# A two-layer graph network: one edge tile in every thirteenth round fetched row by row by SyncE

**Profile.** One profiled execution on the slowest core, in us unless ns is written; L12 is line 12 of the kernel. 1 busy time (PEld: TensorE's weight loads), 2 busy tenths in 40 slices (PEclk: granted clock), 3 DMA queues, 4 the chain that ended last, 5 costly groups with the idle time before them and its releaser, 6 DMA issues.

```text
span 2847.5 us, 47925 instructions
## 1 busy us (share of the span) xinstructions
PE 2440.1 (86%) x15058; PEld 2180.4 (77%) x15058; DVE 1315.2 (46%) x3451; ACT 1443.6 (51%) x3299; POOL 2093.9 (74%) x2168
## 2 busy tenths in 40 slices
PE   2888999999999985778798888898899788788889
PEld 1788889998888874567687777787788777777778
DVE  7866666766677632332322435233422233333332
ACT  7767555555444324545454555545544444444443
POOL 4777777777777777777777777777777777777775
PEclk8578999999999997889899999999999899999989
DMA  8444444444444436433333333333333444344443
GB/s 249 124 117 120 119 122 126 130 127 121 130 129 126 123 105 207 119 107 104 105 107 108 112 109 111 110 106 108 108 107 109 115 117 117 113 117 117 120 117 88
DMA packets 162833, 343.52 MB, mean 121 GB/s; under 512 B 39755, under 2 KB 92937, under 8 KB 162578
## 3 DMA queue, kind: packets, MB, share of 16 engines
q0 software_dynamic: 103296, 281.95, 34.8%
q1 hardware_dynamic: 58604, 56.08, 6.2%
q10 hardware_dynamic: 678, 2.40, 0.3%
HBM read 313.00 MB, written 27.27 MB: 119 GB/s over the span
## 4 chain that ended last, share of the span: by engine, by line
POOL 39%; PE 33%; issue 15%; DVE 6%; ACT 3%; DVEq 2%; DMA 2%; SPq 0%; ACTq 0%
POOL rows L845 39%; PE psum L1946 8%; PE psum L1986 6%; PE psum L1820 5%; PE psum L1833 4%; PE psum L1867 4%; PE psum L1804 1%; DMA rows<-h_rows,src_idx 1%; PE psum L1796 1%; DVE big L1620 1%; PE psum L1974 1%; DVE e_keys L1385 1%; DVEq L1599 1%; ACT big L1049 1%; PE psum L1896 1%
## 5 line engine op out<-in xcount | busy, mean ns | idle before, releaser
L845 POOL DMA_INDIRECT rows<-h_rows,src_idx x2150 | 2062.1, 959 | 694.8 <-issue 642.7
L1946 PE MATMUL psum<-onehot,rows 128*128 128x128 f32 x5484 | 844.1, 300 | 263.2 <-DMA rows<-h_rows,src_idx 203.7
L1946 PEld LDWEIGHTS psum<-onehot,rows 128*128 128x128 f32 x5484 | 793.5, 212 | 343.9 <-DMA rows<-h_rows,src_idx 228.2
L1003 ACT ACTIVATE onehot<-iota_p,typed 128x128 f32<-128x128 f32 x1376 | 420.4, 388 | 445.2 <-PE psum L1946 445.1
L1620 DVE TENSOR_TENSOR big<-big,psum 128x256 f32 x789 | 332.1, 421 | 623.2 <-PE psum L1946 493.4
L1867 PEld LDWEIGHTS psum<-onehot,rows 128*128 128x128 f32 x3116 | 491.6, 210 | 45.5 <-DMA rows<-h_rows,src_idx 15.5
L1867 PE MATMUL psum<-onehot,rows 128*128 128x80 f32 x3116 | 483.6, 284 | 13.0 <-DMA rows<-h_rows,src_idx 12.1
L1820 PE MATMUL psum<-big 128*128 128x256 f32 x1372 | 395.4, 388 | 6.1 <-DVE big L1412 6.1
L1986 PE MATMUL psum<-store,big 128*128 128x256 f32 x1568 | 346.4, 379 | 0.0
L958 ACT ACTIVATE e_node<-e_far,one 128x512 f16<-128x512 f16 x244 | 176.1, 722 | 331.5 <-PE psum L1804 196.6
L1986 PEld LDWEIGHTS psum<-store,big 128*128 128x128 f32 x1568 | 297.9, 190 | 40.5
(11 more groups left out here) (185 smaller groups left out, 1589.4 us busy)
## 6 DMA issues: line engine op xcount, KB each, us to landing
rows<-h_rows,src_idx POOLq DMA_INDIRECT x2150, 2.8
h_rows<-h SPq DMA_DIRECT2D x49, 128.0 KB
rest_rows<-x SPq DMA_DIRECT2D x49, 128.0 KB
w<-rest_rows SPq DMA_DIRECT2D x49, 128.0 KB, 3.0
rows<-in_x_dram SPq DMA_DIRECT2D x12, 512.0 KB, 9.5
h_rows<-big SPq DMA_DIRECT2D x12, 512.0 KB, 5.1
x_in<-in_x_dram SPq DMA_DIRECT2D x48, 128.0 KB
out_dram<-w SPq DMA_DIRECT2D x48, 128.0 KB, 1.9
```

The lines of the kernel that those rows point to most:

```text
L845: pool.indirect_dma_start(out=rows[:, b, k], out_offset=None, in_=table, in_offset=bass.IndirectOffsetOnAxis(ap=of[:, k:k + 1], axis=0),). ...
L1003: last = nc.scalar.activation(onehot[:, seq % 2, k], iota_p[:], ACT.Square, bias=typed[:, order1[r], k:k + 1], scale=-1.0)
L1946: mm = nc.tensor.matmul(of[:, c * P:(c + 1) * P], rows[:, b, k, c * P:(c + 1) * P], onehot[:, seq % 2, k], start=first_one, stop=last_one)
```

**Starting point.**

- median of three runs: 2851.84 us (2850.49 to 2852.89)
- the profiled execution: 2849.26 us
- its span: 2847.5 us
- TensorE matmul busy: 2440.1 us (86%)
- GpSimd busy: 2093.9 us (74%)
- ScalarE busy: 1443.6 us (51%)
- VectorE busy: 1315.2 us (46%)
- mean granted TensorE clock: 0.923 of full speed
- chain that ended last, by engine: POOL 39%, PE 33%, issue 15%, DVE 6%

**Reference program.**

```python
edge_index = jnp.stack([src, dst])
h = jnp.maximum(_layernorm(x, axis=-1), 0.0)
agg = segment_sum(h[src], dst, num_segments=N_NODES)          # layer 0
x = x + relu(((1.0 + eps[0]) * h + agg) @ W1 + b1) @ W2 + b2
h = jnp.maximum(_layernorm(x, axis=-1), 0.0)
hx = jnp.einsum('ni,rio->rno', h, weight)                     # layer 1
msg = hx[edge_type, src]
agg = segment_sum(msg, dst, num_segments=N_NODES)
x = x + agg * ALPHA ** 0.5 + h_bias + (h @ loop_weight) * (1.0 - ALPHA) ** 0.5
```

**Change tried.** In rounds 13, 26, ... 143 of the second layer (eleven rounds) GpSimd gathers seven tiles instead of eight. SyncE fetches the eighth into a buffer of its own, `far`: it loads the tile's 128 source indices into one partition, then for each row reads an index into a register and issues a transfer of that one row from `h1_rows`. The 128 rows are spread over twelve steps, one before each of the twelve rounds' output work; the first step of a tile waits until the former such tile has been used by TensorE. TensorE waits for all 128 rows before the matmuls of that tile.

```diff
--- before.py
+++ after.py
@@ -375,6 +375,19 @@
             return []
         return [n for n, c, _, _, last_one in typed_part(r, q) if c == C - 1 and last_one]
 
+
+    APART = 13
+    FAR = list(range(APART, NR1 - 2 * APART, APART))
+
+    def far_bin(i):
+
+        tile = order1[FAR[i]] * KT + KT - 1
+        return next(n for n, (a, z) in enumerate(type_bins) if a <= tile < z)
+
+    def gathered(seq):
+
+        return tiles_of(group_of(seq)) - (1 if seq >= NR and seq - NR in FAR else 0)
+
     def tiles_of(g):
         return WHOLE + 1 if g == NG - 1 else KT
 
@@ -383,7 +396,7 @@
 
     def rows_count(seq):
 
-        return 16 * sum(tiles_of(group_of(n)) for n in range(seq % SLOTS, seq + 1, SLOTS) if n != NR - 1)
+        return 16 * sum(gathered(n) for n in range(seq % SLOTS, seq + 1, SLOTS) if n != NR - 1)
 
     h0_rows = nc.dram_tensor("h0_rows", (NT * P, D), F32, kind="Internal").ap()
     msg_rows = nc.dram_tensor("msg_rows", (NT * P, R * D), F32, kind="Internal").ap()
@@ -452,6 +465,8 @@
         h1 = sb("h1", [P, D])
         more = sb("more", [P, 3, D])
         stage = sb("stage", [P, D])
+        far = sb("far", [P, D])
+        far_i = sb("far_i", [1, P], I32)
 
         hot = store[:, 0:C * HOTW].rearrange("p (c n) -> p c n", c=C)
         ring = store[:, C * HOTW:C * (HOTW + RING + SLACK)].rearrange("p (c n) -> p c n", c=C)
@@ -595,6 +610,8 @@
         s_evac = sem("s_evac")
         s_dense = sem("s_dense")
         s_staged = sem("s_staged")
+        s_far_i = sem("s_far_i")
+        s_fetched = sem("s_fetched")
         s_dturn = sem("s_dturn")
         s_super = sem("s_super")
         s_cleared = sem("s_cleared")
@@ -757,7 +774,27 @@
                              ).then_inc(s_resident, 16)
             load_final(0)
             load_final(1)
-            for n, f in enumerate(final_order):
+            def fetch(r):
+
+                i, step = divmod(r, APART)
+                if i >= len(FAR) or step >= APART - 1:
+                    return
+                if step == 0:
+                    if i >= 1:
+                        sp.wait_ge(s_bin, far_bin(i - 1) + 1)
+                    first_edge = (order1[FAR[i]] * KT + KT - 1) * P
+                    sp.dma_start(far_i[:], src[first_edge:first_edge + P].rearrange("(o p) -> o p", o=1)
+                                 ).then_inc(s_far_i, 16)
+                    sp.wait_ge(s_far_i, 16 * (i + 1))
+                for p in range(P * step // (APART - 1), P * (step + 1) // (APART - 1)):
+                    row = sp.value_load(far_i[0:1, p:p + 1], min_val=0, max_val=NT * P - 1)
+                    sp.dma_start(far[p:p + 1, :], h1_rows[bass.ds(row, 1), :]).then_inc(s_fetched, 16)
+
+            for r in range(ROUNDS1):
+                fetch(r)
+                if r not in finals:
+                    continue
+                n, f = final_no[finals[r]], finals[r]
                 sp.wait_ge(s_out, n + 1)
                 if f < NT - 1:
                     sp.dma_start(tile_of(out, f), out_sb[n % 2]).then_inc(s_outst[n % 2], 16)
@@ -841,7 +878,7 @@
                     pool.wait_ge(s_group, former + 1)
                 elif former >= NR:
                     pool.wait_ge(s_bin, first_bin[former - NR + 1])
-                for k in range(tiles_of(g)):
+                for k in range(gathered(seq)):
                     pool.indirect_dma_start(
                         out=rows[:, b, k], out_offset=None, in_=table,
                         in_offset=bass.IndirectOffsetOnAxis(ap=of[:, k:k + 1], axis=0),
@@ -1943,7 +1980,11 @@
                         if n == LAST_BIN:
                             pe.wait_ge(s_binned, n - 2)
                     of = bank[LAST_BANKS[c] if n == LAST_BIN else bin_bank[n]]
-                    mm = nc.tensor.matmul(of[:, c * P:(c + 1) * P], rows[:, b, k, c * P:(c + 1) * P],
+                    tile = rows[:, b, k]
+                    if r in FAR and k == KT - 1:
+                        tile = far
+                        pe.wait_ge(s_fetched, 16 * P * (FAR.index(r) + 1))
+                    mm = nc.tensor.matmul(of[:, c * P:(c + 1) * P], tile[:, c * P:(c + 1) * P],
                                           onehot[:, seq % 2, k], start=first_one, stop=last_one)
                     if c == C - 1 and last_one:
                         mm.then_inc(s_bin, 1)
```

**Predicted.** SyncE's row-by-row fetch was taken as the bound: from 1175 us, eleven cycles of 162 us to 2957 us, 260 us of gathers to 3217 us and a 79 us tail gave 3296 us, stated as 3290 us, range 3090 to 3480.

**After the run.** New time over old: 1.1615, so slower.

| | before | with the change |
|---|---|---|
| median of four runs | 2851.16 us (2842.37 to 2852.89) | 3305.97 us (3301.7 to 3321.2) |
| ratio, 95% interval | 1 | 1.1615 (1.1598 to 1.1633) |
| span of the profiled execution | 2847.5 us | 3299.9 us |
| TensorE matmul busy | 2440.1 us | 2445.9 us |
| GpSimd busy | 2093.9 us | 2082.9 us |

What follows compares the result with a forecast made beforehand.

Steps and rivals of the forecast that it cites:

- the row-by-row fetch would become the bound: Second layer, SyncE: fetching one tile row by row takes 162 us a cycle, against 129 us for thirteen rounds of gathers.
- The gain of the removed gathers: GpSimd, second layer: eleven gathers fewer at 1.25 us each save at best 13.8 us, giving some 2838 us.
- The price of a row: SyncE: register load 0.68 us, issue 0.32 us, address operation and gaps make 1.2 us a row, 154 us a tile.
- The late start and the tile buffer: SyncE's last resident load goes out at 1174 us, round 13 is gathered by about 1209 us; each fetch awaits the former tile's use.
- the cycle, 162 us in the sum: SyncE's fetch: 154 us of rows plus about 8 us of other work per tile; eleven cycles end round 143 at about 2957 us.
- the tail, 339 us in the sum: After round 143: 260 us of gathers to 3217 us, then 79 us from the last gather to the span's end.
- The way to the other side: SyncE's row under 0.85 us, by shorter or overlapping register loads: fetch hidden after the first tile, about 2840 us.
- The two figures given for a shorter and a longer row: SyncE's row at the bare 1.0 us gives near 3040 us; an address operation 0.18 us longer gives some 3500 us.

**Why the prediction was right, and where two of its steps were off.**

**The main cause: SyncE could not issue 128 rows in thirteen rounds.** The prediction said that the row-by-row fetch would become the bound, since SyncE's own instructions for a row, times 128, are longer than the 129 us in which GpSimd gathers thirteen rounds. So it was: the kernel went from 2851.16 us to 3305.97 us, a ratio of 1.1615 (1.1598 to 1.1633), and TensorE waited 519.4 us for the fetched rows, once for each of the eleven tiles. A row took 1.24 us and the cycle from one fetched tile's use to the next 168 us. Three runs show that this is the cause, and not the transfers:
- With the same 128 transfers a tile but constant rows, so without register loads, a row took 0.30 us and the kernel 2834.77 us, 0.49% less than before (0.29% to 0.69%).
- With six tiles fetched, one every twentieth round from round 40, at the same price a row, a cycle has some 200 us; TensorE never waited for them and the kernel took 2843.07 us, 0.18% less than before (0.04% to 0.32%).
- With loads and transfers issued in batches of four to six, the row fell to about 1.04 us (132.7 us from the first load to the last transfer, over 128), the cycle to 139.9 us and the time to 2992.88 us. Eleven cycles shorter by 28 us are 309 us; the time fell by 313 us.

**The gain of the removed gathers.** It was put at 11 x 1.25 us = 13.8 us, from GpSimd's 0.95 us of work and 0.30 us to the next gather. The run with constant rows, where TensorE waits for no fetched row, took 12 us less than the 2847.08 us of before that was measured beside it (by the ratio's interval 8 to 20 us): the term stands. In the change itself it is buried under the waits.

**The price of a row.** It was estimated at 1.2 us, from one register load of 0.47 + 0.18 + 0.03 us and one issue of 0.32 us plus gaps; 1.24 us was measured. The parts moved against each other: load 0.492 us, its checks 0.152 and 0.018 us, address operations 0.037 and 0.029 us, issue 0.255 us, sum 0.98 us, and 0.26 us for the gaps, of 0.03 to 0.05 us each, between them. The Trainium skill, page "DMA: Bandwidth & Descriptors", section "Latency and other measured facts", puts the floor of a `tensor_load` near 600 ns. The trace of the change has it at 492 ns in turn with transfers, and that of the run with the register loads alone at 265 ns behind another load, so the measurement decides.

**The late start and the tile buffer.** The prediction let the first fetch begin when the resident loads are out, at about 1175 us, and each later one when the tile before it has been used. Both held. The first index list was asked for at 1175.8 us, and the first wait was 114.9 us, over twice any later one. When round 13 was left out, and the chain began with round 26, the time fell by 132 us to 3173.77 us, far more than one eleventh of the loss (41 us), because that lateness went too.

**First step off: the cycle, 162 us in the sum, 168 us measured.** Over eleven tiles, from 1175.8 us to the end of the last wait at 3017.6 us, it is 167.4 us on average. Some 5 us of the difference are the row, 128 x 0.04 us. The prediction had the last wait end at 2957 us, 61 us too early.

**Second step off: the tail, 339 us in the sum, 282 us measured.** The prediction took 260 us of gathers and 79 us behind the last one. It took the last gather from the chain of waits, where GpSimd's last piece stands at 2767.57 us. But the chain had only passed to TensorE there: GpSimd's own timeline goes on, to its last gather, which starts at 2822.55 us and ends 24 us ahead of the end of the span:

```profile
2821.30 0.95 POOL L845 DMA_INDIRECT rows<-h_rows,src_idx  x1 [0.30 <-issue]
2822.55 0.95 POOL L845 DMA_INDIRECT rows<-h_rows,src_idx  x1 [0.30 <-issue]
```

With the change the last gather starts at 3275.57 us and ends 23 us ahead of the end; from the end of the last wait at 3017.6 us to there it is 259 us, so the 260 us of gathers held. With the true tail the sum would have come to 2957 + 260 + 24 = 3241 us, still slower than before by far, but 65 us below what was measured. The two errors, 61 us too little and 57 us too much, cancelled; that the forecast of 3290 us lies within 0.5% is in that measure luck.

**The way to the other side.** The prediction said that with a row under 0.85 us the time would be about 2840 us. It named the first tile as the exception but gave its lateness no cost. The run with the register loads alone, at 0.55 us a row, took 2852.85 us, 0.24% more than before (0.10% to 0.37%): its cycle was short enough, yet the first tile, which TensorE had to wait 26.5 us for, cost more than eleven gathers save. That wait stopped GpSimd for 18.0 us, and the run took 18 us more than the one with constant rows; the rest of the wait went into the row buffers that GpSimd could still fill. Worked out from the trace, the first tile starts at 1175.8 us and TensorE needs it at 1339.85 - 114.90 = 1225 us; with the index list's 2.4 us that leaves 47 us for 128 rows, or at most 0.37 us each. Only the run with constant rows was below that. The two figures given for a shorter and a longer row don't follow from the prediction's own sum either: a row of 1.0 us makes the cycle 136 us and the end 1175 + 11 x 136 + 339 = 3010 us, not 3040, and 0.18 us more a row makes it 185 us and the end 3549 us, not 3500. No run had either row; the nearest, at 1.04 us, took 2992.88 us.

**What to carry to other kernels.**

An engine that waits most of the time isn't free room: count what one item costs its sequencer, with the register load, its checks and the gaps, multiply by the items in a period, and compare with the period. Work handed to it in a closed chain, one buffer that is asked for again only when used, makes that sum the pace of the kernel as soon as it is longer, and a late start of the first item costs time on a stage that has no slack, less only what its buffers take up (18 of 26.5 us in the run with the register loads alone). A chain of waits tells where the end was decided, not when an engine did its last work; for the latter read the engine's own timeline.

**What the runs showed of the hardware.**

A register load on SyncE had two prices: 0.265 us at the median behind other loads (the run that kept the register loads and dropped the row transfers), 0.492 us where each one followed a transfer's issue (the change). Loads and transfers in batches of four to six brought the median to 0.267 us, with the first load of a batch at 0.53 us in the lines shown, and the transfer's issue from 0.255 to 0.225 us; this order alone made the kernel 313 us faster than the change. So loads alone (0.55 us) and constant transfers alone (0.30 us) sum to 0.85 us, while in turn they took 1.24 us. Of the 0.39 us between, 0.23 us is the longer load, and the address operations with their gaps are about 0.15 us. Why a load behind a transfer takes longer was not tried. A single load at the end of the kernel before, 1.4 us behind a transfer's issue and with no other load ahead of it, took 0.47 us as well, so it may be that loads behind a load are the cheap case rather than those behind a transfer the dear one.

The granted TensorE clock fell from 0.923 to 0.871 in the mean. The fall belongs to the waits: from 1230 to 1339 us of the change's span, where TensorE did nothing, the granted clock was 0.50 of full speed, the lower of its two levels (1.2 GHz), and it was still 0.50 from 1340 to 1345 us, right behind the wait; over 1345 to 1400 us it was 0.94. So the matmuls with the fetched tile took 0.421 us each at the median, against 0.275 us in the run with constant rows, where nothing had been waited for. It is a small part of the 452 us: the matmuls were busy for 2445.9 us against 2440.1 us, and from the end of the first wait to the request for the next index list, the only part of a cycle that hangs on TensorE, there were 3.8 us of 168, 42 us over eleven cycles, of which the lower clock can be only a part.
